# One query product for two attention heads, score products of two tiles interleaved, and new instruction orders in a graph attention stage

## The chip, the cores and the metric

The kernel runs on one core of a Trainium2 chip. The metric is the device time of one execution, in microseconds (us). TensorE multiplies matrices and transposes into PSUM; VectorE, ScalarE and GpSimd work on elements; SyncE issues the DMAs. Each engine takes its instructions in the order written and waits on semaphores.

## The reference

The network is four residual layers on x of 8 batches x 1024 nodes x 64 channels. All but the first are left as they are. The first is graph attention with 8 heads and an output layer of the same kind:

```python
def gat_layer(x, graph, W, b):
    h = x @ W
    s = jnp.einsum('bnd,bmd->bnm', h, h) * graph
    s = jnp.where(s == 0.0, NEG_INF, s)
    a = jax.nn.softmax(s, axis=2)
    return jnp.einsum('bnm,bmd->bnd', a, h) + b
heads = jax.vmap(lambda W, b: gat_layer(flow_x, graph, W, b))(Wh, bh)
cat = jnp.moveaxis(heads, 0, 2).reshape(B, N, H * D)
x = jax.nn.leaky_relu(cat, negative_slope=0.01)
out = gat_layer(x, graph, W_out, b_out)
return jax.nn.leaky_relu(out, negative_slope=0.01)
```

`graph` is the 1024 x 1024 adjacency matrix of zeros and ones, `W` of a head is 64 x 128.

## The kernel before

`attention_stream` computes this layer; `late_layers` the other three, behind it. The work is cut into 72 units: 64 (batch, head) pairs, and one output unit per batch. A unit has eight score tiles of 128 nodes x 1024 nodes, handled two to a period, so four periods `j` = 0 to 3 per unit and 288 periods `p` in all. The two tiles of a period are called early and late.

Scores use the Gram matrix of a head, W Wᵀ (64 x 64): the query is `gram` times x transposed, and a tile of scores is (query tile)ᵀ times x transposed. `x_t` holds x transposed with nodes 0 to 511 on partitions 0 to 63 and nodes 512 to 1023 on partitions 64 to 127, and `q` holds the query of all 1024 nodes twice, on either half of the partitions. For that `gram` holds the Gram matrix twice side by side, and `query` (L283) makes two products, one for each half of the array's rows, which ScalarE copies into `q` (L554). `score` (L311) makes two products per tile, one per half of the nodes; the two slots of the PSUM tensor `S` belong to the late and the early tile.

A tile then goes through these steps:
- VectorE multiplies the scores with the graph into SBUF (`product`, L427), which frees the slot of `S` (semaphore `taken`).
- The floor, -1e16 where the product is zero, is made by VectorE for the early tile (`flooring`, L432) and by GpSimd for the late one (L663). VectorE adds it and takes the row maximum in one instruction (`maximum`, L440, CUSTOM_DVE_ANT_0 in the trace).
- ScalarE takes the exponential with row sums (`exponent`, L544).
- TensorE transposes the tile in eight blocks (`turn_tile`, L325) into two of three rotating PSUM banks (`turn`); ScalarE copies them to `weights_t` (`take_turned`, L551).
- In the next unit TensorE multiplies the weights with x (`mixing`, L348), a quarter per period.

After that, for a head: VectorE scales the mixture (`take_mixed`, L456), TensorE multiplies it with W (`back`, L359), ScalarE adds bias and leak into `cat` (L574), TensorE multiplies with the head's rows of W_out (`out`, L373), and VectorE adds this into `sums` (`add_heads`, L467). Side work has fixed periods: x transposed for the next batch (`turn_x`, L298) and its copy in j = 0, the next unit's query in j = 1, `back` in j = 2, `out` in j = 3. The banks of `turn` are handed out beforehand in the order in which TensorE fills them (`take_banks`).

The order on each engine is written by hand in a loop over `p`. TensorE: mixing, output product, transposes of the late tile of p-2 and of the early tile of p-1, scores of p+1, side work. VectorE: late product of p, late maximum of p-1, early product of p, floor, head's sum, early maximum of p, reciprocal, mixture. ScalarE: side copies, late copies of p-2, late exponential of p-1, early copies of p-1, early exponential of p. An output unit scores with `sums` in place of x, and its query is `sums` copied to both halves by a product with a shifted identity (L292).

Of the kernel before, what the change touches and what calls it, by code (L numbers as in the profile page):

```python
# [25 lines left out]
P = 128  # L26
# [6 lines left out]
HALF = N // 2  # L33
PAIRS = B // 2
# [77 lines left out]
def attention_stream(nc, k, x, adj, Wh, bh, W_out, b_out, x_cur, weights_t):  # L112
# [23 lines left out]

    def tile_of(t):
        p = t // 2
        return p // STEPS_IN, 2 * (p % STEPS_IN) + (1 - t % 2)
# [10 lines left out]
    def side_work(p):  # L150
# [5 lines left out]
        if j == 1 and kind(u + 1):  # L156
            return "query", u + 1
# [15 lines left out]
    take_banks(("x_t", 0), 1)  # L173
    take_banks(("query", 0), 2)
    for p in range(END):
        if out_unit(p) is not None:
            take_banks(("out", out_unit(p)), 1)
# [6 lines left out]
        if name:  # L184
            take_banks((name, u), 1 if name in ("x_t", "values") else 2)

    with ExitStack() as local:
# [11 lines left out]
        gram, head_b = sb("gram", [P, HEADS, P]), sb("head_b", [P, HEADS])  # L199
        bias = sb("bias", [P, C])  # L200
        x_t = sb("x_t", [P, 2, HALF])
        sums = sb("sums", [P, 4, HALF])
        q = sb("q", [P, 2, N])
# [9 lines left out]
        paired = sb("paired", [P, TPH, 2, C])  # L213
# [59 lines left out]
        def _(pe):  # L273
# [5 lines left out]
            def query(u):  # L279
                xs = x_t[:, batch(u) % 2, :] if kind(u) == HEAD else sums[:, batch(u) % 4, :]  # L280
                if kind(u) == HEAD:
                    wait_taken(pe, "x_t", units.index((HEAD, batch(u), 0)), 0)
                    pe.wait_ge(grams_in, 2)  # L283
                else:
                    wait_taken(pe, "out", units.index((HEAD, batch(u), HEADS - 1)), 0)
                for half in range(2):
                    rows = slice(half * C, (half + 1) * C)
                    bank, full = bank_for("query", u, half)
                    if kind(u) == HEAD:
                        pe.matmul(bank, gram[rows, units[u][2], :], xs[rows, :], start=True, stop=True).then_inc(full, 1)  # L290
                    else:
                        pe.matmul(bank, k[f"dup{half}"][:, :], xs, start=True, stop=True).then_inc(full, 1)  # L292
# [14 lines left out]
            def score(t):  # L307
                u, i = tile_of(t)
                slot, n = t % 2, t // 2
# [1213 lines left out]
```

## Time and profile before

| what | value |
|---|---|
| time, median of 3 runs (range) | 2667.16 us (2665.2 to 2668.3) |
| the profiled execution: its time, its span | 2667.97 us, 2666.2 us |
| busy, share of the span: TensorE, VectorE, ScalarE, GpSimd | 96%, 79%, 64%, 53% |
| mean granted clock of TensorE | 0.986 |

The times above are of whole executions; the span is what the profiler recorded, from the first instruction to the last. Busy shares are means over the whole span, in which the attention stage takes about the first 1890 us and the later layers the rest. In the rows, L numbers are lines of this kernel, `st_` marks buffers of the attention stage, PE is TensorE, DVE VectorE, ACT ScalarE and POOL GpSimd. A matmul's start is recorded and its end modelled.

### The profile page before, as it was taken

The numbers are of one execution on the slowest core, as the hardware profiler recorded it, in microseconds if no ns is written. First come the engines' busy times: TensorE is split into PE (matmuls) and PEld (weight loads), VectorE is DVE, ScalarE is ACT, GpSimd is POOL, SyncE is SP. The second block draws the span as 40 slices with busy tenths as digits, with TensorE's granted clock in tenths as the row PEclk, the third lists the DMA queues.
The fourth block names the chain that finished last, engine by engine and source line by source line (L and its number), as shares of the span: only waits on it lengthen the run. The fifth ranks groups of instructions, "written<-read, shape, count | busy, mean of one in ns | idle before, by whom it ended". The sixth has DMA issues, their size and how long they took to land. (4 is left out here: it accounts for less than half of the span.)

```text
span 2666.2 us, 37522 instructions
## 1 busy us (share of the span) xinstructions
PE 2564.8 (96%) x13403; PEld 1311.1 (49%) x13403; DVE 2096.7 (79%) x3205; ACT 1703.1 (64%) x3108; POOL 1412.1 (53%) x382
## 2 busy tenths in 40 slices
PE   7999999999999999999999999999899999999885
PEld 4454555555555545554554545455434445444454
DVE  7988889889889888988989889888373556457357
ACT  5777777777777777777777777777201134344476
POOL 6776777777667677776767767666420100000100
PEclk9999999999999999999999999999899999999898
DMA  4000000000000000000000000000100000000000
GB/s 111 9 13 13 9 9 9 13 9 9 13 9 9 13 9 9 9 13 13 9 13 9 13 13 9 13 9 1 28 1 1 0 1 1 5 5 5 5 5 13
DMA packets 106636, 30.48 MB, mean 11 GB/s; under 512 B 96150, under 2 KB 97238, under 8 KB 106454
## 3 DMA queue, kind: packets, MB, share of 16 engines
q1 hardware_dynamic: 106454, 28.08, 5.4%
q8 instruction: 111, 1.82, 0.4%
q14 instruction: 71, 0.58, 0.1%
HBM read 25.70 MB, written 2.36 MB: 11 GB/s over the span
## 5 line engine op out<-in xcount | busy, mean ns | idle before, releaser
L663 POOL TENSOR_SCALAR st_floor_l<-st_tiles 128x1024 bf16<-128x1024 f32 x288 | 1305.7, 4534 | 523.6 <-DVE st_tiles L427 523.6
L551 ACT ACTIVATE turned<-st_turn 128x512 f32<-128x512 f32 x1152 | 625.2, 599 | 422.9 <-PE st_turn L325 422.8
L427 DVE TENSOR_TENSOR st_tiles<-st_S,graph 128x1024 f32<-128x1024 f32 x576 | 703.6, 1222 | 164.9 <-PE st_S L316 162.8
L544 ACT ACTIVATE st_tiles<-st_tiles,st_neg_max 128x1024 f32<-128x1024 f32 x576 | 667.1, 1158 | 10.7 <-DVE st_neg_max L440 10.4
L325 PEld LDWEIGHTS st_turn<-ident,st_tiles 128*128 128x128 f32 x4608 | 493.3, 141 | 257.4 <-issue 129.6
L325 PE MATMUL st_turn<-ident,st_tiles 128*128 128x128 f32 x4608 | 579.2, 278 | 5.7 <-ACT st_tiles L544 4.6
L316 PE MATMUL st_S<-st_x_t,st_q 64*128 64x512 f32 x2048 | 510.1, 615 | 1.9 <-ACT st_q L557 1.2
L348 PE MATMUL st_mix<-turned,x_cur 128*64 128x512 f32 x2048 | 495.9, 605 | 0.0
L440 DVE CUSTOM_DVE_ANT_0 st_tiles<-st_tiles,st_floor_e 128x1024 f32<-128x1024 f32 x288 | 352.7, 1225 | 7.6
L440 DVE CUSTOM_DVE_ANT_0 st_tiles<-st_tiles,st_floor_l 128x1024 f32<-128x1024 f32 x288 | 351.2, 1219 | 0.0
L348 PEld LDWEIGHTS st_mix<-turned,x_cur 128*64 128x64 f32 x2048 | 124.2, 136 | 329.8 <-issue 287.1
L1169 DVE SCALAR_TENSOR_TENSOR x_cur<-la_wide,la_emb,x_cur 128x128 f32<-128x128 f32 x512 | 178.8, 351 | 106.7 <-PE la_wide L943 90.2
L316 PEld LDWEIGHTS st_S<-st_x_t,st_q 64*128 64x128 f32 x2048 | 176.1, 186 | 168.3 <-issue 148.1
L432 DVE TENSOR_SCALAR st_floor_e<-st_tiles 128x1024 bf16<-128x1024 f32 x288 | 199.8, 694 | 9.6
L943 PE MATMUL la_wide<-la_w,la_order 64*128 64x512 f32 x768 | 181.0, 605 | 3.7 <-DVE x_cur L1169 3.1
L961 PE MATMUL la_thin<-turned,la_v 128*128 128x512 f32 x384 | 174.2, 607 | 2.0 <-DVE la_v L1184 2.0
L1467 POOL COPY la_odd<-graph 64x512 f32<-64x512 f32 x16 | 13.5, 844 | 301.2 <-ACT graph L1335 300.7
L1451 POOL COPY la_v<-x_cur 128x1024 f32<-128x1024 f32 x4 | 4.1, 1037 | 236.7 <-DVE x_cur L1119 236.7
L1323 ACT ACTIVATE la_even<-la_thin 64x512 f32<-64x512 f32 x24 | 14.2, 592 | 175.2 <-PE la_thin L961 175.2
L961 PEld LDWEIGHTS la_thin<-turned,la_v 128*128 128x128 f32 x384 | 72.6, 194 | 96.9 <-issue 93.2
L544 ACT ACTIVATION_READ_ACCUMULATOR st_tiles<-st_tiles,st_neg_max 128x1 f32 x576 | 120.0, 208 | 0.0
L943 PEld LDWEIGHTS la_wide<-la_w,la_order 64*128 64x128 f32 x768 | 69.3, 186 | 91.3 <-issue 77.6
(172 smaller groups left out, 2172.7 us busy)
## 6 DMA issues: line engine op xcount, KB each, us to landing
st_scale<-st_scratch SPq DMA_DIRECT2D x128, 128.0 KB, 3.7
graph<-in_adj SPq DMA_DIRECT2D x8, 512.0 KB, 8.7
x_cur<-in_x SPq DMA_DIRECT2D x8, 256.0 KB, 5.0
out<-x_cur SPq DMA_DIRECT2D x8, 256.0 KB, 2.6
la_w<-in_L_gnn_weight SPq DMA_DIRECT2D x6, 256.0 KB, 4.4
st_scratch<-st_row_inv SPq DMA_DIRECT2D x64, 4.0 KB
st_head_w<-in_L_gnn_Wh SPq DMA_DIRECT2D x2, 256.0 KB, 4.0
st_out_w<-in_L_gnn_W_out SPq DMA_DIRECT2D x1, 256.0 KB, 10.8
```

Of the source, the lines that this page charges most:

```text
L316: last = pe.matmul(S[:, slot, at(0, half, HALF)], q[rows, u % 2, at(0, i, P)], xs[rows, :], start=True, stop=True)
L325: last = pe.transpose(bank[:, at(0, j, P)], tiles[:, t % RING, at(0, g * TPH + j, P)], k["ident"][:, :])
L348: last = pe.matmul(mix[half * C:(half + 1) * C, :], value, weights_t[:, u % 2, m, at(0, half, HALF)], start=m == 0, stop=m == NT - 1)
L427: dve.tensor_tensor(tiles[:, t % RING, :], S[:, slot, :], k["graph"][:, i, :], ALU.mult).then_inc(taken[slot], 1)
L432: dve.tensor_scalar(floor_e[:, p % 2, :], tiles[:, early(p) % RING, :], 0.0, NEG_HEADS, ALU.is_equal, ALU.mult).then_inc(floor_e_in, 1)
L440: dve.tensor_tensor_reduce(tiles[:, t % RING, :], tiles[:, t % RING, :], floor[:, p % 2, :], -1.0, BIG, ALU.add, ALU.min, neg_max[:, u % 4 ...
L544: act.activation(tiles[:, t % RING, :], tiles[:, t % RING, :], ACT.Exp, bias=neg_max[:, u % 4, i:i + 1], scale=-1.0, accum_out=row_sum[:, ...
L551: act.activation(weights_t[:, u % 2, g * TPH:(g + 1) * TPH, at(0, i, P)], bank.rearrange("p (t n) -> p t n", t=TPH), ACT.Copy).then_inc(fr ...
L663: pool.tensor_scalar(floor_l[:, p % 2, :], tiles[:, late(p) % RING, :], 0.0, NEG_HEADS, ALU.is_equal, ALU.mult).then_inc(floor_l_in, 1)
L943: last = pe.matmul(bank[:, q, :], orders[order][rows, at(0, t, P)], w[rows, order, at(0, d_half, HALF)], start=order == 0, stop=order == O ...
L961: last = pe.matmul(bank, v[:, m, 0:P], graph_t[:, m, at(0, half, HALF)], start=m == 0, stop=m == NT - 1)
L1169: last = dve.scalar_tensor_tensor(out=acc, in0=banks[:, :, at(0, j, C)], scalar=emb[:, t, d:d + 1], in1=acc, op0=ALU.mult, op1=ALU.add)
```

## The change

- One query product pair serves two heads. `x_t` holds all 1024 nodes on both halves of the partitions; `gram` holds the Gram matrices of two heads side by side, in the other order on the lower rows. The product for nodes 0 to 511 gives the even head's query on partitions 0 to 63 and the odd head's on 64 to 127, the one for nodes 512 to 1023 the reverse. A query is made in front of even heads (and output units) only.
- The two tiles of a period are now tile j and tile j+4. One of them is scored on the upper, the other on the lower 64 rows of the array, and their products alternate. The first of them waits until both slots of `S` are free.
- For this, x is transposed in eight blocks instead of four per batch, from a copy that GpSimd makes with each x twice. `gram` is filled by eight smaller copies. An output unit's query copy goes into `x_t`, and its scores use `sums` as the tile side.
- The head's output product is issued at the end of its period, behind the scores, and added by VectorE in the next period between the two products.
- VectorE's order is late product, (head's sum), early product, (mixture), floor, late maximum of p-1, early maximum. ScalarE makes both pairs of copies first and then both exponentials.

```diff
 def tile_of(t):
     p = t // 2
-    return p // STEPS_IN, 2 * (p % STEPS_IN) + (1 - t % 2)
+    return p // STEPS_IN, p % STEPS_IN + TPH * half_of(p // STEPS_IN, t % 2)
...
-        if j == 1 and kind(u + 1):
+        if j == 1 and (kind(u + 1) == OUTPUT or kind(u + 1) == HEAD and units[u + 1][2] % 2 == 0):
             return "query", u + 1
...
             def query(u):
-                xs = x_t[:, batch(u) % 2, :] if kind(u) == HEAD else sums[:, batch(u) % 4, :]
                 if kind(u) == HEAD:
-                    wait_taken(pe, "x_t", units.index((HEAD, batch(u), 0)), 0)
-                    pe.wait_ge(grams_in, 2)
+                    for half in range(2):
+                        wait_taken(pe, "x_t", units.index((HEAD, batch(u), 0)), half)
+                    pe.wait_ge(grams_in, 8)
+                    for half in range(2):
+                        rows = slice(half * C, (half + 1) * C)
+                        bank, full = bank_for("query", u, half)
+                        pe.matmul(bank, gram[rows, units[u][2] // 2].rearrange("p a c -> p (a c)"),
+                                  x_t[rows, batch(u) % 2, at(0, half, HALF)], start=True, stop=True).then_inc(full, 1)
...
             def turn_x(u):
                 pe.wait_ge(paired_in, batch(u) + 1)
-                bank, full = bank_for("x_t", u, 0)
-                for t in range(TPH):
-                    last = pe.transpose(bank[:, at(0, t, P)], paired[:, t].rearrange("p a c -> p (a c)"), k["ident"][:, :])
-                last.then_inc(full, 1)
+                for half in range(2):
+                    bank, full = bank_for("x_t", u, half)
+                    for t in range(TPH):
+                        last = pe.transpose(bank[:, at(0, t, P)], paired[:, half * TPH + t].rearrange("p a c -> p (a c)"),
+                                            k["ident"][:, :])
+                    last.then_inc(full, 1)
...
-            def score(t):
...
+            def score(p):
+                u, j = p // STEPS_IN, p % STEPS_IN
...
+                for side in range(2):
+                    wait_count(pe, taken[side], p)
+                for half in range(2):
+                    for side in range(2):
+                        rows = slice(side * C, (side + 1) * C)
+                        own = (q[rows, duo(u) % 2, half_of(u, side), at(0, j, P)] if kind(u) == HEAD
+                               else sums[rows, batch(u) % 4, at(0, j, P)])
+                        last = pe.matmul(S[:, side, at(0, half, HALF)], own, x_t[rows, batch(u) % 2, at(0, half, HALF)],
+                                         start=True, stop=True)
+                        if half:
+                            last.then_inc(scored[side], 1)
...
             for p in range(END):
                 u, part = mix_part(p)
                 if u is not None:
                     mixing(u, part)
-                if out_unit(p) is not None:
-                    out(out_unit(p))
                 for t in (late(p - 2), early(p - 1)):
                     if 0 <= t < 2 * TOTAL:
                         turn_tile(t)
                 if p + 1 < TOTAL:
-                    score(late(p + 1))
-                    score(early(p + 1))
+                    score(p + 1)
...
+                if out_unit(p) is not None:
+                    out(out_unit(p))
...
                 dve.wait_ge(grams_mm, g + 1)
-                dve.tensor_copy(gram[:, 4 * g:4 * g + 4, :],
-                                S[:, g, HALF:N].rearrange("p (h d) -> p h d", h=4)).then_inc(grams_in, 1)
+                for side in range(2):
+                    rows = slice(side * C, (side + 1) * C)
+                    grams = S[rows, g, HALF:HALF + 4 * C].rearrange("p (k a c) -> p k a c", k=2, a=2)
+                    for a in range(2):
+                        dve.tensor_copy(gram[rows, 2 * g:2 * g + 2, a, :], grams[:, :, a ^ side, :]).then_inc(grams_in, 1)
             for p in range(END):
                 u, j = p // STEPS_IN, p % STEPS_IN
                 if p < TOTAL:
                     product(late(p))
+                if out_unit(p - 1) is not None:
+                    add_heads(out_unit(p - 1))
+                if p < TOTAL:
+                    product(early(p))
+                if j == 1 and kind(u - 2):
+                    take_mixed(u - 2)
+                if p < TOTAL:
+                    flooring(p)
+                if j == 3 and kind(u - 2) == OUTPUT:
+                    take_output(u - 2)
                 if 1 <= p <= TOTAL:
                     maximum(late(p - 1))
-                if p < TOTAL:
-                    product(early(p))
-                if j == 3 and kind(u - 2) == OUTPUT:
-                    take_output(u - 2)
-                if p < TOTAL:
-                    flooring(p)
-                if j == 3 and kind(u - 2) == HEAD:
-                    add_heads(u - 2)
                 if p < TOTAL:
                     maximum(early(p))
                 if j == 1 and kind(u - 1):
                     inverse(u - 1)
-                if j == 1 and kind(u - 2):
-                    take_mixed(u - 2)
...
                 if 0 <= late(p - 2) < 2 * TOTAL:
                     take_turned(late(p - 2))
+                if 0 <= early(p - 1) < 2 * TOTAL:
+                    take_turned(early(p - 1))
                 if 0 <= late(p - 1) < 2 * TOTAL:
                     exponent(late(p - 1))
-                if 0 <= early(p - 1) < 2 * TOTAL:
-                    take_turned(early(p - 1))
                 if p < TOTAL:
                     exponent(early(p))
...
-                pool.tensor_copy(paired.rearrange("p t a c -> p a t c"),
-                                 x_cur[:, :, b, :].rearrange("p (a t) c -> p a t c", a=2)).then_inc(paired_in, 1)
+                pool.tensor_copy(paired[:, :, :, :], x_cur[:, :, b, :].unsqueeze(2).broadcast_to([P, NT, 2, C])).then_inc(paired_in, 1)
```

## Rows read from the trace of the kernel before

**Rows 1.** Busy time by stretch (columns: stretch, its length, engines, clock, DMA)
```profile
500.00:1000.00 500.00, 500.00 (x2754) 253.13 (x2753) 446.30 (x607) 379.22 (x704) 359.52 (x85) 1.00 0.06 10
```

**Rows 2.** Timeline of TensorE, 1020 to 1037 us (start, length, line, operation)
```profile
1020.62 1.99 PE L316 MATMUL st_S<-st_x_t,st_q 64*128 64x512 f32 x8
1022.44 1.02 PE L290 MATMUL st_turn<-st_x_t,st_gram 64*128 64x512 f32 x4
1023.40 1.94 PE L348 MATMUL st_mix<-turned,st_values 128*64 128x512 f32 x8
1025.27 2.01 PE L325 MATMUL st_turn<-ident,st_tiles 128*128 128x128 f32 x16
1027.20 1.99 PE L316 MATMUL st_S<-st_x_t,st_q 64*128 64x512 f32 x8
1029.02 1.02 PE L359 MATMUL st_turn<-st_mixed,st_head_w 64*128 64x512 f32 x4
1029.98 1.94 PE L348 MATMUL st_mix<-turned,st_values 128*64 128x512 f32 x8
1031.74 1.03 PE L373 MATMUL st_turn<-st_cat,st_out_w 128*64 128x512 f32 x4
1032.70 2.02 PE L325 MATMUL st_turn<-ident,st_tiles 128*128 128x128 f32 x16
1034.65 1.99 PE L316 MATMUL st_S<-st_x_t,st_q 64*128 64x512 f32 x8
1036.57 1.94 PE L348 MATMUL st_mix<-turned,st_values 128*64 128x512 f32 x8
```

**Rows 3.** Timeline of VectorE in the first periods, before any mixing
```profile
27.99 1.22 DVE L427 TENSOR_TENSOR st_tiles<-st_S,graph 128x1024 f32<-128x1024 f32 x1
...
30.27 1.22 DVE L427 TENSOR_TENSOR st_tiles<-st_S,graph 128x1024 f32<-128x1024 f32 x1
31.52 0.69 DVE L432 TENSOR_SCALAR st_floor_e<-st_tiles 128x1024 bf16<-128x1024 f32 x1
32.25 1.22 DVE L440 CUSTOM_DVE_ANT_0 st_tiles<-st_tiles,st_floor_e 128x1024 f32<-128x1024 f32 x1
...
33.40 1.22 DVE L427 TENSOR_TENSOR st_tiles<-st_S,graph 128x1024 f32<-128x1024 f32 x1
```

**Rows 4.** Groups of instructions by line, VectorE, 0 to 1900 us
```profile
L456 DVE TENSOR_TENSOR st_mixed<-st_mix,st_scale 128x512 f32<-128x512 f32 x64 | 41.0, 641 | 0.0
L467 DVE TENSOR_TENSOR st_sums<-st_sums,st_turn 128x512 f32<-128x512 f32 x56 | 38.6, 689 | 11.9 <-PE st_turn L373 11.3 <-issue 0.6
```

**Rows 5.** The page's costliest groups (busy us, mean ns; idle before, its releaser)
```profile
L663 POOL TENSOR_SCALAR st_floor_l<-st_tiles 128x1024 bf16<-128x1024 f32 x288 | 1305.7, 4534 | 523.6 <-DVE st_tiles L427 523.6
L551 ACT ACTIVATE turned<-st_turn 128x512 f32<-128x512 f32 x1152 | 625.2, 599 | 422.9 <-PE st_turn L325 422.8
...
L544 ACT ACTIVATE st_tiles<-st_tiles,st_neg_max 128x1024 f32<-128x1024 f32 x576 | 667.1, 1158 | 10.7 <-DVE st_neg_max L440 10.4
```

**Rows 6.** Timeline of TensorE where x of batch 7 is transposed
```profile
1526.92 0.66 PE L298 MATMUL st_turn<-ident,st_paired 128*128 128x128 f32 x4
1527.51 1.94 PE L348 MATMUL st_mix<-turned,x_cur 128*64 128x512 f32 x8
```

**Rows 7.** Timeline of all engines at the start
```profile
9.23 0.61 POOL L652 COPY st_paired<-x_cur 128x512 f32<-128x512 f32 x1 [7.75 <-DMA x_cur<-in_x]
...
18.32 2.35 DVE L427 TENSOR_TENSOR st_tiles<-st_S,graph 128x1024 f32<-128x1024 f32 x2 [3.67 <-PE st_S L316]
19.63 3.65 POOL L663 TENSOR_SCALAR st_floor_l<-st_tiles 128x1024 bf16<-128x1024 f32 x1 [9.79 <-DVE st_tiles L427]
```

**Rows 8.** Timeline of all engines in the stage's last periods
```profile
1854.72 1.23 DVE L440 CUSTOM_DVE_ANT_0 st_tiles<-st_tiles,st_floor_e 128x1024 f32<-128x1024 f32 x1
...
1855.74 1.35 POOL L639 TENSOR_TENSOR st_y<-st_y,st_bias 128x512 f32<-128x512 f32 x1
...
1855.87 2.30 DVE L440 CUSTOM_DVE_ANT_0 st_tiles<-st_tiles,st_floor_l 128x1024 f32<-128x1024 f32 x1
```

More of the change, by code:

```diff
@@ L33 @@
 HALF = N // 2
+QUARTER = N // 4
 PAIRS = B // 2
@@ L135, in late, with half_of, duo @@
         return 2 * p + 1
+    def half_of(u, side):
+        return side ^ (units[u][2] % 2 if kind(u) == HEAD else 0)
+    def duo(u):
+        return heads_before[u] // 2
     def tile_of(t):
         p = t // 2
-        return p // STEPS_IN, 2 * (p % STEPS_IN) + (1 - t % 2)
+        return p // STEPS_IN, p % STEPS_IN + TPH * half_of(p // STEPS_IN, t % 2)
     turn_uses, turn_places = [0, 0, 0], {}
@@ L184, in attention_stream @@
         if name:
-            take_banks((name, u), 1 if name in ("x_t", "values") else 2)
+            take_banks((name, u), 1 if name == "values" else 2)
+        if out_unit(p) is not None:
+            take_banks(("out", out_unit(p)), 1)
     with ExitStack() as local:
@@ L305, in turn_sums @@
                 last.then_inc(full, 1)
-            def score(t):
-                u, i = tile_of(t)
-                slot, n = t % 2, t // 2
-                xs = x_t[:, batch(u) % 2, :] if kind(u) == HEAD else sums[:, batch(u) % 4, :]
+            def score(p):
+                u, j = p // STEPS_IN, p % STEPS_IN
                 for half in range(2):
-                    wait_taken(pe, "query", u, half)
-                wait_count(pe, taken[slot], n)
+                    wait_taken(pe, "query", u - 1 if kind(u) == HEAD and units[u][2] % 2 and kind(u - 1) == HEAD else
+                               u - 2 if kind(u) == HEAD and units[u][2] % 2 else u, half)
+                for side in range(2):
+                    wait_count(pe, taken[side], p)
                 for half in range(2):
-                    rows = slice(half * C, (half + 1) * C)
-                    last = pe.matmul(S[:, slot, at(0, half, HALF)], q[rows, u % 2, at(0, i, P)], xs[rows, :],
-                                     start=True, stop=True)
-                last.then_inc(scored[slot], 1)
+                    for side in range(2):
[6 more added lines that the diff above has]
+                            last.then_inc(scored[side], 1)
             def turn_tile(t):
@@ L390, in _ @@
             query(0)
-            score(late(0))
-            score(early(0))
+            score(0)
             for p in range(END):
@@ L415, in _ @@
                     query(u)
+                if out_unit(p) is not None:
+                    out(out_unit(p))
         @block.vector
@@ L679, in late_layers @@
     RING = 4
-    QUARTER = 2 * P
     def pair_at(period, lag):
```

35 lines of the change are left out of this document (16 added, 19 removed).

## The prediction

> **What bounds the kernel now.** I read the table of stretches first. In the middle of the attention stage TensorE is busy for 500.00 of 500.00 us at a granted clock of 1.00, VectorE for 446.30, ScalarE for 379.22, GpSimd for 359.52 [rows 1]. A busy TensorE may hide short stalls, so its timeline comes next, read by start-to-start steps, because ends are modelled [rows 2]. One period of the loop is sixteen transposes, four score products and a part of the mixing: transposes to scores 1.93 us (1025.27 to 1027.20), scores to mixing 1.92 (1034.65 to 1036.57), mixing to transposes 1.87 (1023.40 to 1025.27), together 5.72. The reader is to see that a kind of step has the same length wherever it comes back: nothing there waits for another engine. Side work adds to that: scores to query 1.82 and query to mixing 0.96, against 1.92 without it, so a query costs 0.86; the back-product of a head the same (1.82, 0.96); its output product 1.76 + 0.96 - 1.87 = 0.85. A unit (one head, four periods) takes 4 x 5.72 + 2 x 0.86 + 0.85 = 25.45 us.
>
> VectorE is the runner-up. At the start, before there is any mixing, it runs without a gap and sets the pace: product and older maximum 2.28 us (27.99 to 30.27), product 1.25, floor 0.73, maximum 1.15, in all 5.41 from 27.99 to 33.40 [rows 3]. With 0.64 per unit for taking the mixture and 0.69 for adding the head's output [rows 4] that is 4 x 5.41 + 1.33 = 23.0 us, 2.45 below TensorE. ScalarE stands idle for 422.9 us in front of its 1152 copies of turned tiles, four to a period, so 1.5 us per period, waiting for TensorE; GpSimd's floor takes 4.53 us of a period and waits for VectorE [rows 5].
>
> **The change part by part.** What shortens TensorE's row of steps shortens the run, as long as the others keep up.
>
> *Query for two heads.* 64 queries of heads become 32. Each one removed takes its 0.86 us off TensorE, since mixing then follows the scores directly, the 1.92 step. The one for the second head falls into the start, where VectorE sets the pace, and saves nothing. 31 x 0.86 = 26.7 us. Its two ScalarE copies go too; that engine is no bound: 0. The saving is 0 only if TensorE is not the limit, against rows 1 and 2.
>
> *x turned for both halves of the array.* Eight transposes for four, in each of 7 batches inside the stage. Four cost 0.59 now (1526.92 to 1527.51) [rows 6]; four more are a quarter of the 1.93 step, 0.48. 7 x 0.48 = +3.4 us, bounds 0 and 7 x 0.59 = 4.1. The second copy on ScalarE lies in its 1.5 us of waiting, GpSimd's longer copy in its wait for VectorE.
>
> *Scores side by side.* Still four products with four weight loads, alternating between the upper and the lower 64 rows, as now: 1.92 stays. But both tiles must have been taken out of PSUM before the first product may start, where each slot had its own wait. Queued behind that wait on TensorE are side work, mixing and all later transposes, and so ScalarE's copies. Counted from the end of one period's scores, VectorE has done both products after 1.14 + 1.25 = 2.4 us (3.1 where the head's sum now stands between them); TensorE comes back after mixing and transposes, 1.87 + 1.93 = 3.8, or 4.7 where output, back or query lie in front. The head's sum falls in a window with the output product in it. At least 1.3 us to spare: 0.
>
> *New order on VectorE and ScalarE.* The same instructions, so 23.0 us per unit again, against a new mean of 25.45 - 0.43 = 25.02. The heaviest window, with the mixture, has 6.05 us of work in a plain 5.72; the 0.3 by which VectorE is then late is inside the 1.3 and is made good in the next windows with side work. After the scores the older maximum ends at 1.14 + 1.25 + 0.73 + 1.14 = 4.3 us, the younger at 5.4, the exponentials (1.16 us each [rows 5] and a short read) near 5.6 and 6.9. TensorE wants these tiles at 3.8 + 1.92 + 1.87 = 7.6 and one later. ScalarE has four copies of 0.60, two exponentials and at most two side copies, 5.9 us and the reads, in a window of 5.72 + 0.86 = 6.58: about 0.5 us to spare, the shortest cover. Where it is gone TensorE stalls by what is missing. I take 0.
>
> *Output product behind the scores.* It stood between mixing and transposes, now between scores (64 rows) and mixing (64 columns). A change of array form shows as 0.10 us (scores to query 1.82, to mixing 1.92; mixing to output 1.76, to transposes 1.87) [rows 2]; there are as many of them in either place. 0, with 64 x 0.10 = 6.4 us either way as bounds.
>
> *Start and end.* The pairing copy of 0.61 us [rows 7] has twice the elements, four more transposes are 0.48, so 1.1 later; the Gram products have half the columns and may give up to 1 of it back. Eight small copies stand for two of 128x512 (0.69, the form in rows 4): between -0.5 and 8 x 0.69 - 1.4 = +4.1; a quarter of the elements each is nearer to the low end, 0.3. VectorE's first product, which at 18.32 waits for the scores [rows 7], now waits for four products instead of two, half of 1.92. Sum +1.4, bounds 0 and 5.5. The graph tiles, now wanted in the order 4, 0, 5, 1, are loaded as before, and today it is TensorE that the first product waits for: 0. The stage's end and the later layers: 0.
>
> **Sum.** -26.7 + 3.4 + 1.4 = -21.9 us. The profiled execution took 2667.97 us with a span of 2666.2; 2667.97 - 21.9 = 2646.1. It lies 0.81 above the median of the runs, 2667.16, so I forecast 2645.3 us. With the start and the x transposes at their lower bounds it is 2640.5, at their upper ones 2650; part of the output product's bounds stretches this to 2639 and 2653.
>
> **Rivals.**
>
> *A dearer pair of maxima (slower).* In the new order two maxima follow each other on VectorE in every period. The stage's end has one such pair today, and there the second takes 2.30 us, not 1.22 [rows 8]. Were that the price of the pair, 1.08, a VectorE unit is 4 x (5.41 + 1.08) + 1.33 = 27.3 us against 25.45 now: 72 x 1.85 = +133 us, 2800. VectorE becomes the bound from (25.02 - 23.0) / 4 = 0.5 us per pair on, and from 0.6 the run is slower than before. Against it: GpSimd's addition of the bias ran from 1855.74 for 1.35 us, and the maximum that started in it at 1855.87 ended at 1858.17, 1.08 us behind that addition; it looks held by GpSimd, not by its forerunner, and that addition comes only 8 times in the run. Chance 0.08.
>
> *GpSimd's floor stretched (slower).* The other way round, VectorE may hold GpSimd: floor, maximum and maximum now run without a break beside GpSimd's floor. Its first one, beside one VectorE floor and one maximum, took 3.65 us [rows 7]; the usual one, which starts just behind an older maximum, 4.53 [rows 5]. The new place starts behind a product, which would make it 3.65 again; with 1.22 more for a second maximum on top of 4.53 it is 5.75, still below the mean period of 25.02 / 4 = 6.26. It decides only above that; with both maxima on top (6.97) the run would be 288 x (6.97 - 6.36) = 176 us longer, 2843. Chance 0.02.
> The Trainium skill (GPSIMD Engine Reference, section Key points) says that GpSimd shares its access to SBUF with VectorE and contends with VectorE instructions that have two SBUF inputs, which speaks against this order. By that rule alone floor and maxima would hold each other in every period and the 2843 stand; the trace agrees where an addition on GpSimd meets a maximum (2.30 us), not where the floor does, as the maxima beside it stay at 1.22.
>
> *Part given back.* The covers are short: if in one window of each unit VectorE or ScalarE is 0.15 us later than TensorE can bear, 72 x 0.15 = 11 us return: 2656, between 2650 and 2662. For it: the common wait for both slots, and 0.5 us as shortest cover. Against: each step of TensorE is at its least today although such waits are there. Chance 0.12.
>
> *It does nothing.* TensorE only looks full, and the query filled a gap: 2667. Against: the way from scores to mixing takes 1.92 without a query and 2.78 with one. Chance 0.04.
>
> **How the numbers follow.** Forecast 0.74, own range 2639 to 2653. Range for 8 in 10: this and the greater part of the partial case, 2639 to 2657; left out are the rest of that case, no gain, and the two slower ones. About 0.2% (5.3 us) is what a measurement of this kernel can tell from no change. Faster: 0.74 + 0.12 = 0.86; same 0.04; slower 0.08 + 0.02 = 0.10.
>
> **What would show it.** Right: TensorE at 100% in the middle stretch, steps of 1.92 from scores to mixing where every second query stood, 0.59 grown to 1.07 at the x transposes, output to mixing near 0.86, and maxima side by side at 1.22. Wrong: transposes or scores on TensorE with gaps, released by ScalarE or VectorE; a mean period above 6.3 us; a second maximum over 1.7 us; VectorE at 100% instead of TensorE.

## The result, and the profile after

The changed kernel takes 2648.77 us (median of 4 runs, 2648.19 to 2649.41) against 2667.73 us for the kernel before in the same comparison (2665.2 to 2668.74): ratio 0.993, 95% interval 0.9913 to 0.9948. That is 19.0 us less; the forecast was 21.9 less and 2645.3 us, so the time lies 3.5 us above it and inside the range. The profiled execution took 2649.41 us with a span of 2647.6 us, 18.6 shorter than the span before.

First the table of stretches of the changed kernel, for the middle of the stage, with the columns of [rows 1]:

```profile
500.00:1000.00 500.00, 500.00 (x2772) 250.63 (x2770) 443.63 (x615) 378.35 (x699) 298.82 (x85) 1.00 0.06 10
```

TensorE is still full and its clock whole, and VectorE is still second. GpSimd has 61 us less to do than in [rows 1], though its instructions are the same there; that is taken up below.

TensorE's timeline of the changed kernel, five periods:

```profile
1006.23 1.99 PE L329 MATMUL st_S<-st_x_t,st_q 64*128 64x512 f32 x8
1008.15 1.94 PE L362 MATMUL st_mix<-turned,x_cur 128*64 128x512 f32 x8
1010.02 2.00 PE L339 MATMUL st_turn<-ident,st_tiles 128*128 128x128 f32 x16
1011.94 1.99 PE L329 MATMUL st_S<-st_x_t,st_q 64*128 64x512 f32 x8
1013.76 1.02 PE L294 MATMUL st_turn<-st_x_t,st_gram 64*128 64x512 f32 x4
1014.72 1.94 PE L362 MATMUL st_mix<-turned,st_values 128*64 128x512 f32 x8
1016.59 2.00 PE L339 MATMUL st_turn<-ident,st_tiles 128*128 128x128 f32 x16
1018.52 1.99 PE L329 MATMUL st_S<-st_x_t,st_q 64*128 64x512 f32 x8
1020.34 1.02 PE L373 MATMUL st_turn<-st_mixed,st_head_w 64*128 64x512 f32 x4
1021.30 1.94 PE L362 MATMUL st_mix<-turned,st_values 128*64 128x512 f32 x8
1023.16 2.00 PE L339 MATMUL st_turn<-ident,st_tiles 128*128 128x128 f32 x16
1025.10 1.99 PE L329 MATMUL st_S<-st_x_t,st_q 64*128 64x512 f32 x8
1027.02 1.08 PE L387 MATMUL st_turn<-st_cat,st_out_w 128*64 128x512 f32 x4
1027.92 1.89 PE L362 MATMUL st_mix<-turned,st_values 128*64 128x512 f32 x8
1029.74 2.00 PE L339 MATMUL st_turn<-ident,st_tiles 128*128 128x128 f32 x16
```

Read from start to start, as in [rows 2]: scores to mixing 1.92 (1006.23 to 1008.15), mixing to transposes 1.87, transposes to scores 1.92. The plain period is the old one. A query still costs 1.82 + 0.96 - 1.92 = 0.86 where there is one (1011.94 to 1014.72). The output product now stands between scores and mixing (1025.10, 1027.02, 1027.92, 1029.74): 1.92 + 0.90 + 1.82 = 4.64, the sum that mixing, output product and transposes had in [rows 2], 1.92 + 1.76 + 0.96. The two changes of array form have moved and are still two.

The x transposes of batch 7 in the changed kernel, to be held against [rows 6]:

```profile
1510.06 1.09 PE L307 MATMUL st_turn<-ident,st_paired 128*128 128x128 f32 x8
1511.09 1.94 PE L362 MATMUL st_mix<-turned,x_cur 128*64 128x512 f32 x8
```

Eight take 1.03 to the next instruction where four took 0.59: +0.44.

VectorE in the changed kernel, one period in the ramp before the first mixing, to be held against [rows 3]:

```profile
28.19 2.36 DVE L439 TENSOR_TENSOR st_tiles<-st_S,graph 128x1024 f32<-128x1024 f32 x2 [2.09 <-PE st_S L329]
30.58 0.69 DVE L444 TENSOR_SCALAR st_floor_e<-st_tiles 128x1024 bf16<-128x1024 f32 x1
31.19 1.22 DVE L452 CUSTOM_DVE_ANT_0 st_tiles<-st_tiles,st_floor_l 128x1024 f32<-128x1024 f32 x1
...
32.33 1.22 DVE L452 CUSTOM_DVE_ANT_0 st_tiles<-st_tiles,st_floor_e 128x1024 f32<-128x1024 f32 x1
...
33.48 2.35 DVE L439 TENSOR_TENSOR st_tiles<-st_S,graph 128x1024 f32<-128x1024 f32 x2
```

From products to products 5.29 us, against 5.41 in [rows 3]. The two maxima stand side by side and take 1.22 each, 1.14 and 1.15 from start to start. The old order's step of 0.73 from floor to maximum is now 0.61.

The costliest group of the changed kernel's page, GpSimd's floor, with the columns of [rows 5]:

```profile
L681 POOL TENSOR_SCALAR st_floor_l<-st_tiles 128x1024 bf16<-128x1024 f32 x288 | 1045.5, 3630 | 746.4 <-DVE st_tiles L439 746.4
```

3.63 us instead of 4.53: it starts behind a product now.

Where the 18.6 us of the two spans lie, from start to start on TensorE. Up to the first mixing the changed kernel is 4.9 us later. From the first scores behind that mixing to the stage's last scores (this is what "the stage" means in the experiments) it is 25.0 us shorter: 61 periods with a query of 6.58 us each (401.3) have become 30 (197.3) and the 31 others plain ones of 5.72, which is 26.7 less; 7 periods with x transposes went from 6.31 to 6.74, 3.1 more; the 64 back-products and 64 output products, together in one period before (64 x 7.45, with 64 plain periods beside them) and now in two (128 x 6.58), give 1.0 less; and the plain periods 0.4 less in all (5.718 to 5.714 on average). The late layers, whose code is the same, are 1.4 us longer (776.2 to 777.6).

### The profile page after: what moved, and what is told of

Read it like the earlier page. It is cut to its first block and busy times, and to the rows that moved or that the text cites. A ratio compares the mean times of both kernels' runs of the same rounds, so it can differ in the third digit from the quotient of the medians.

```text
span 2647.6 us, 37278 instructions
## 1 busy us (share of the span) xinstructions
PE 2544.5 (96%) x13307; PEld 1290.0 (49%) x13307; DVE 2066.3 (78%) x3211; ACT 1680.7 (63%) x3052; POOL 1170.4 (44%) x382
## 3 DMA queue, kind: packets, MB, share of 16 engines
q8 instruction: 111, 1.82, 0.4%
## 5 line engine op out<-in xcount | busy, mean ns | idle before, releaser
L681 POOL TENSOR_SCALAR st_floor_l<-st_tiles 128x1024 bf16<-128x1024 f32 x288 | 1045.5, 3630 | 746.4 <-DVE st_tiles L439 746.4
L566 ACT ACTIVATE turned<-st_turn 128x512 f32<-128x512 f32 x1152 | 595.2, 603 | 409.0 <-PE st_turn L339 408.9
L439 DVE TENSOR_TENSOR st_tiles<-st_S,graph 128x1024 f32<-128x1024 f32 x576 | 680.7, 1214 | 195.2 <-PE st_S L329 195.2
```

What stands on the lines that cost most here:

```text
L439: dve.tensor_tensor(tiles[:, t % RING, :], S[:, slot, :], k["graph"][:, i, :], ALU.mult).then_inc(taken[slot], 1)
L566: act.activation(weights_t[:, u % 2, g * TPH:(g + 1) * TPH, at(0, i, P)], bank.rearrange("p (t n) -> p t n", t=TPH), ACT.Copy).then_inc(fr ...
L681: pool.tensor_scalar(floor_l[:, p % 2, :], tiles[:, late(p) % RING, :], 0.0, NEG_HEADS, ALU.is_equal, ALU.mult).then_inc(floor_l_in, 1)
```

## The experiments

Each kernel differs from the changed kernel (*orders_only* from the kernel before) by the diff shown. Ratios are to the kernel before, run beside it.

**query_each.** A query is made for every head again. The one for an odd head is written to a buffer that nothing reads, so the work (two products, two ScalarE copies) returns and nothing else changes.

```diff
-        if j == 1 and (kind(u + 1) == OUTPUT or kind(u + 1) == HEAD and units[u + 1][2] % 2 == 0):
+        if j == 1 and kind(u + 1):
...
+                        place = spare_q if units[u][2] % 2 else q[:, duo(u) % 2]
```

> The changed kernel with a query product pair in front of every odd head as well; its two ScalarE copies go into a spare buffer that nothing reads. Theory (TensorE is the bound and the removed queries are the whole gain): 31 more queries of 0.86 us inside the stage, +26.7 us against the changed kernel, about 2675 us, which is some 8 us slower than the kernel before, because the x transposes and the start remain. Rival (the gain came from the new orders or the scores side by side): within 5 us of the changed kernel, 2649 to 2654.

2677.36 us, ratio 1.0028 (1.0019 to 1.0037): 28.6 above the changed kernel. In its profile there are 61 periods of 6.58 us with a query again (401.4 us), and the stage takes 1797.5 us instead of 1770.2, +27.3 (31 x 0.86 = 26.7). The whole gain is the products that are no longer issued.

**out_old.** The output product goes back to its place between mixing and transposes. Its bank is then wanted again by the transposes that follow, so the head's sum moves too, behind the floor of the same period.

```diff
                     mixing(u, part)
+                if out_unit(p) is not None:
+                    out(out_unit(p))
                 for t in (late(p - 2), early(p - 1)):
...
-                if out_unit(p) is not None:
-                    out(out_unit(p))
...
-                if out_unit(p - 1) is not None:
-                    add_heads(out_unit(p - 1))
...
+                if out_unit(p) is not None:
+                    add_heads(out_unit(p))
```

> The changed kernel with the head's output product back between mixing and transposes and its sum on VectorE behind the floor of the same period. Theory of the record (the place of the product is neutral, the number of changes of array form is the same): 2649 within 3 us. Rival: the PSUM bank of the product is wanted again by the fourth transposed block group 1.87 + 0.96 + 3 x 0.48 = 4.3 us after the scores, while the sum behind two products and the floor ends at 1.14 + 1.25 + 0.73 + 0.6 = 3.7 us and later where VectorE is late; a stall of 0 to 0.3 us per head, up to 19 us, 2649 to 2668.

2651.34 us, ratio 0.9931 (0.9919 to 0.9944). The stage takes 1771.3 instead of 1770.2: 64 periods of 7.45 and 158 plain ones of 5.72. The place is worth 1.1 us there. Another 2.1 lie ahead of the first mixing in its profile, where no output product has run, so the 2.6 by which the medians differ are not shown to be the price of the place.

**orders_only.** The kernel before with nothing but the new orders on VectorE and ScalarE.

```diff
-                if 1 <= p <= TOTAL:
-                    maximum(late(p - 1))
...
+                if j == 1 and kind(u - 2):
+                    take_mixed(u - 2)
+                if p < TOTAL:
+                    flooring(p)
+                if j == 3 and kind(u - 2) == OUTPUT:
+                    take_output(u - 2)
+                if 1 <= p <= TOTAL:
+                    maximum(late(p - 1))
...
-                if 0 <= late(p - 1) < 2 * TOTAL:
-                    exponent(late(p - 1))
...
+                if 0 <= late(p - 1) < 2 * TOTAL:
+                    exponent(late(p - 1))
```

> The kernel before with the new orders on VectorE and ScalarE alone; queries, scores and output product as before (the head's sum stands between the products of its own period and the floor). Theory (TensorE is the bound; orders move work inside covers): the same as the kernel before, 2667 within 4 us. Rival (the orders themselves bring the gain): 2650 or less.

2668.37 us, ratio 0.9996 (0.9987 to 1.0005). Alone the orders change nothing that can be measured.

**both_old.** The changed kernel with both old orders: the older maximum between the two products, the floor behind the head's sum, and ScalarE's late exponential in front of the early copies.

```diff
-                if out_unit(p - 1) is not None:
-                    add_heads(out_unit(p - 1))
+                if 1 <= p <= TOTAL:
+                    maximum(late(p - 1))
                 if p < TOTAL:
                     product(early(p))
...
+                if out_unit(p - 1) is not None:
+                    add_heads(out_unit(p - 1))
...
-                if 0 <= early(p - 1) < 2 * TOTAL:
-                    take_turned(early(p - 1))
                 if 0 <= late(p - 1) < 2 * TOTAL:
                     exponent(late(p - 1))
+                if 0 <= early(p - 1) < 2 * TOTAL:
+                    take_turned(early(p - 1))
```

> The changed kernel with VectorE's and ScalarE's orders of before (older maximum between the two products, each copy pair followed by its exponential; the head's sum in the next period but behind both products). Theory of the record (these orders only move work inside covers): the same as the changed kernel, 2649 within 3 us. Rival (the joint wait of the scores for both slots needs the new VectorE order): with a maximum between the products both slots are free only 1.14 + 1.14 + 1.25 = 3.5 us after the scores, against 3.8 us at which TensorE comes back; in the window after the mixture, where VectorE is 0.3 us and more late, TensorE stalls, some 0.2 to 0.6 us in each of 72 units: 14 to 43 us slower than the changed kernel, 2663 to 2692.

2727.05 us, ratio 1.0217 (1.0203 to 1.0231): 78 us above the changed kernel and more than the range given. TensorE's timeline of it, around an output product (in brackets: idle before, and its releaser):

```profile
1123.75 1.09 PE L339 MATMUL st_turn<-ident,st_tiles 128*128 128x128 f32 x8
1125.41 1.06 PE L339 MATMUL st_turn<-ident,st_tiles 128*128 128x128 f32 x8 [0.56 <-DVE st_sums L479]
```

And its middle stretch in the table of stretches:

```profile
500.00:1000.00 500.00, 486.00 (x2669) 246.18 (x2668) 433.55 (x592) 363.69 (x673) 351.76 (x83) 1.00 0.06 10
```

The second half of the transposes waits for the head's sum. The output product holds one of three rotating banks, the sum that frees it now stands behind product, maximum and product, and the transposes need that bank. Periods with an output product take 7.30 instead of 6.58 (64 x 0.72 = 46 us); plain ones lose another 25 together, and 4 lie ahead of the first mixing. VectorE itself is less busy than in the changed kernel (433.55).

**max_between.** Only the older maximum goes back between the two products.

```diff
+                if 1 <= p <= TOTAL:
+                    maximum(late(p - 1))
                 if p < TOTAL:
                     product(early(p))
...
-                if 1 <= p <= TOTAL:
-                    maximum(late(p - 1))
```

> The changed kernel with the older maximum back between the two products on VectorE, all else (the head's sum behind the first product, ScalarE's order) as changed. The run with both orders of before lost 73 us in the stage: 64 x 0.72 = 46 in the windows with an output product and 25 in the plain ones. Theory (two waits: the joint wait for both score slots in plain windows, the head's sum behind both products in the others): here the first loss stays for every plain window and the second goes: 20 to 35 us slower than the changed kernel, 2669 to 2684. Rival (ScalarE's order made the loss): as fast as the changed kernel, 2649 within 3.

2692.95 us, ratio 1.0089 (1.0075 to 1.0103): +44. One line of TensorE shows the place, in an output unit:

```profile
1005.54 1.99 PE L329 MATMUL st_S<-st_x_t,st_sums 64*128 64x512 f32 x8 [0.23 <-DVE st_tiles L439]
```

The scores wait for the second product. The direction was right, the size too small, and the theory held in part only. The plain periods lose 11.9 us in all, not 25. The periods with an output product, whose loss was to go, are 0.31 longer each (64 x 0.31 = 19.8 us). Five periods with an output unit's back-product lose 5.4 together, and 5.0 lie ahead of the first mixing. The timeline of all engines in a period with an output product shows one more wait:

```profile
664.48 3.63 POOL L681 TENSOR_SCALAR st_floor_l<-st_tiles 128x1024 bf16<-128x1024 f32 x1 [2.07 <-DVE st_tiles L439]
...
664.90 1.69 DVE L452 CUSTOM_DVE_ANT_0 st_tiles<-st_tiles,st_floor_l 128x1024 f32<-128x1024 f32 x1
...
666.52 1.21 DVE L439 TENSOR_TENSOR st_tiles<-st_S,graph 128x1024 f32<-128x1024 f32 x1
...
667.99 1.99 PE L329 MATMUL st_S<-st_x_t,st_q 64*128 64x512 f32 x8 [0.24 <-DVE st_tiles L439]
```

With the head's sum in front of it, the maximum starts 0.42 us behind the start of GpSimd's floor, and in all 64 of these periods it takes 1.69 us or 1.68 instead of 1.22. The second product and the scores come behind it. These 0.47 us are more than the 0.31 that such a period loses. That the floor holds the maximum is read from these times; no run moves the floor alone.

**act_old.** Only ScalarE's old order: the late exponential in front of the early copies.

```diff
-                if 0 <= early(p - 1) < 2 * TOTAL:
-                    take_turned(early(p - 1))
                 if 0 <= late(p - 1) < 2 * TOTAL:
                     exponent(late(p - 1))
+                if 0 <= early(p - 1) < 2 * TOTAL:
+                    take_turned(early(p - 1))
```

> The changed kernel with ScalarE's order of before alone (each pair of copies followed by its exponential). Theory (ScalarE has half a microsecond and more to spare in each window, in either order): the same as the changed kernel, 2649 within 3 us. Rival (the older maximum now comes 4.3 us after the scores, so an exponential that waits for it holds up the copies of the early tile behind it and with them the banks that TensorE wants): plain windows longer by 0.1 to 0.5 us, 2660 to 2720.

2704.75 us, ratio 1.0133 (1.012 to 1.0147): +56. The theory, that this order is free, fell. Here the middle stretch does not help: it shows TensorE 499.90 of 500 busy. Only start-to-start steps show the loss. ScalarE's timeline of this kernel:

```profile
1024.04 1.15 ACT L559 ACTIVATE st_tiles<-st_tiles,st_neg_max 128x1024 f32<-128x1024 f32 x1 [0.76 <-DVE st_neg_max L452]
...
1025.18 1.06 ACT L566 ACTIVATE turned<-st_turn 128x512 f32<-128x512 f32 x2
```

TensorE's over the same microseconds:

```profile
1023.43 1.99 PE L329 MATMUL st_S<-st_x_t,st_sums 64*128 64x512 f32 x8
1025.25 1.69 PE L373 MATMUL st_turn<-st_mixed,st_head_w 64*128 64x512 f32 x4
```

ScalarE waits 0.76 us for the older maximum, which the new VectorE order makes later, and behind that waiting exponential stand the two copies that free the banks. TensorE's back-product needs such a bank: 1.69 us instead of 1.02. Its busy time is drawn through the stall, so a busy share of 100% hid 0.67 us here. The 30 periods with a query take 7.61 on average instead of 6.58 (+31 us in all), those with a back-product lose 20 us, and the plain ones stay at 5.72. In *both_old* ScalarE has this same order, but the older maximum is early again, and there the periods with a query and with a back-product are at 6.58: the order costs only beside the later maximum.

**dve_more.** A copy of 128x512 on VectorE, which nothing reads, behind the younger maximum of each period.

```diff
                     maximum(early(p))
+                    dve.tensor_copy(spare[:, :], k["graph"][:, 0, 0:HALF])
```

> The changed kernel with one more VectorE copy of 128x512 from SBUF to SBUF, some 0.37 us by half of its 128x1024 floor, behind the younger maximum in each period; nothing reads it. Theory of the record (VectorE has about half a microsecond per period to spare): its period becomes 5.28 + 0.37 = 5.65, still below 5.72; no more than 4 us longer in the stage, and 7 x 0.37 = 2.6 us at the start, 2650 to 2656. Rival (the covers are used up, as the runs with one old order suggest, where a fraction of a microsecond cost 40 us and more): 20 us longer or more.

2654.67 us, ratio 0.9956 (0.9943 to 0.9968), 5.4 above the changed kernel measured beside it (*changed_again*, below). Its middle stretch:

```profile
500.00:1000.00 500.00, 499.48 (x2758) 249.64 (x2758) 473.43 (x693) 379.43 (x697) 297.14 (x86) 1.00 0.06 10
```

The copy takes 0.42 us in 269 of the 288 periods and more in the others, 140 us of VectorE in all, and the stage grows by 2.8 us; in the ramp, which VectorE paces, a period is 5.62 instead of 5.28. So VectorE's spare time is real, at that place in the order.

**start_busy, start_full, gram_wide, changed_again.** These concern the 4.9 us ahead of the first mixing. TensorE's timeline of the changed kernel there:

```profile
15.27 1.46 PE L294 MATMUL st_turn<-st_x_t,st_gram 64*128 64x512 f32 x4 [1.35 <-DVE st_gram L524]
17.93 3.78 PE L329 MATMUL st_S<-st_x_t,st_q 64*128 64x512 f32 x8 [1.20 <-ACT st_q L573]
24.36 3.78 PE L329 MATMUL st_S<-st_x_t,st_q 64*128 64x512 f32 x8 [2.65 <-DVE st_tiles L439]
...
30.80 1.99 PE L329 MATMUL st_S<-st_x_t,st_q 64*128 64x512 f32 x8 [0.91 <-DVE st_tiles L439]
```

The table of stretches of the changed kernel over the same time (the last column but two is the granted clock):

```profile
10.00:18.00 8.00, 5.45 (x30) 4.22 (x29) 2.61 (x9) 2.28 (x4) 0.00 (x0) 0.87 1.03 410
18.00:24.00 6.00, 3.71 (x8) 1.16 (x8) 2.25 (x2) 0.00 (x0) 0.93 (x1) 0.50 0.76 143
24.00:30.00 6.00, 5.53 (x16) 2.84 (x16) 3.85 (x6) 1.91 (x4) 3.22 (x2) 0.53 1.06 217
```

The same stretches of the kernel before:

```profile
10.00:18.00 8.00, 5.89 (x28) 4.60 (x30) 1.76 (x3) 1.69 (x3) 0.00 (x0) 1.00 1.03 411
18.00:24.00 6.00, 3.40 (x15) 0.89 (x11) 5.62 (x7) 1.24 (x2) 3.77 (x2) 1.00 0.84 167
24.00:30.00 6.00, 4.84 (x25) 2.46 (x26) 5.93 (x8) 4.10 (x8) 5.13 (x2) 1.00 1.11 209
```

The granted clock falls to 0.50, the 1.2 GHz level, and the first two groups of scores take 3.78 us where later ones take 1.99; before, it stayed at 1.00. Ahead of the fall TensorE has the Gram products, 64 columns wide instead of 128 (a part of the change that the list of changes does not name), and a pause of 1.35 us; the pauses of 1.20 and 2.65 us follow. *start_busy* puts one product of 512 columns, whose output nothing reads, on either side of the first query; *start_full* adds three more around the first periods; *start_full_again* is the same kernel once more; *gram_wide* makes the Gram products 128 columns wide as before, and copies the half that is wanted; *changed_again* is the changed kernel itself.

```diff
+            pe.matmul(mix[:, :], k["ident"][:, :], head_w[:, 0:4, :].rearrange("p h d -> p (h d)"), start=True, stop=True)
             query(0)
+            pe.matmul(mix[:, :], k["ident"][:, :], head_w[:, 4:8, :].rearrange("p h d -> p (h d)"), start=True, stop=True)
             score(0)
```
```diff
-                last = pe.matmul(S[:, h // 4, HALF + (h % 4) * C:HALF + (h % 4 + 1) * C], wt[:, h, :], wt[:, h, 0:C],
+                last = pe.matmul(S[:, h // 4, HALF + (h % 4) * P:HALF + (h % 4 + 1) * P], wt[:, h, :], wt[:, h, :],
```

> The changed kernel with two more 512-column products on TensorE in its two pauses at the start (behind the Gram products, behind the first query), into the mixing bank, which the first mixing overwrites. Theory (the start lost 3.4 us because the granted clock was 0.50 from 18 to 30 us, after pauses of 1.35 and 1.20 us): the clock stays at 1.00, the first two groups of scores take 1.99 instead of 3.78 us, and the run is 3 to 4 us shorter, 2645. Rival (the clock falls there whatever TensorE does in the pauses, or the added products delay the query): no shorter, 2649 to 2651, first scores still 3.78 us.

> The changed kernel with products of 512 columns in TensorE's pauses at the start, into the mixing bank: one behind the Gram products, one behind the first query, two behind the first scores and one in front of the third. With the first two alone the first scores took 1.99 us but the second group still 3.68, at a clock of 0.83 to 0.89 from 18 to 30 us, and 2646.1 was measured. Theory (each pause at the start costs clock): clock 1.00 to 30 us, second scores 1.99 us, 1.5 to 2 us less than that run, 2644. Rival (the added products delay the second scores by as much): 2646 to 2648.

> The changed kernel once more, unaltered, so that the start's variants below have it beside them. Expected: 18 to 21 us below the kernel before, ratio 0.992 to 0.9935, clock near 0.5 from 18 to 30 us, first two score groups 3.78 us each.

> The kernel with all five filling products at the start, once more beside the changed kernel. In its first profile the clock was 1.00 up to 30 us and the first mixing began at 50.38 us instead of 54.70. Theory (the lower clock at the start is the larger part of the 3.5 us by which the start was costed too low): 3 to 4.5 us shorter than the changed kernel of this set. Rival (what the start gains is lost elsewhere, or does not stand out from the spread): within 1 us of it.

> The changed kernel with the Gram products of 128 columns again (as before the change; the right half is not read). Theory (the narrower Gram products, 2.4 instead of 3.1 us, leave TensorE with too little work in front of its pause of 1.35 us, and that starts the fall of the clock): clock 1.00 up to 18 us, first scores 1.99 us; the clock may still fall in the later pause of 2.65 us, as in the run with two filling products. 1 to 3 us shorter than the changed kernel. Rival (the pauses alone decide): first scores 3.78 us as before, same time or up to 0.7 us longer.

| kernel | us (range) | ratio (95%) | clock, 10-18 / 18-24 / 24-30 us |
|---|---|---|---|
| start_busy | 2646.12 (2645.5 to 2648.56) | 0.9913 (0.9899 to 0.9926) | 1.00 / 0.83 / 0.89 |
| start_full | 2648.01 (2645.53 to 2648.41) | 0.9921 (0.9907 to 0.9934) | 1.00 / 1.00 / 1.00 |
| changed_again | 2649.25 (2648.72 to 2650.83) | 0.9938 (0.9924 to 0.9951) | 0.82 / 0.68 / 0.72 |
| start_full_again | 2647.26 (2645.41 to 2648.0) | 0.9925 (0.9913 to 0.9938) | 1.00 / 1.00 / 1.00 |
| gram_wide | 2646.55 (2645.38 to 2648.24) | 0.9925 (0.9913 to 0.9937) | 1.00 / 0.94 / 0.77 |

TensorE's timeline of *gram_wide* at the same place:

```profile
17.68 1.99 PE L329 MATMUL st_S<-st_x_t,st_q 64*128 64x512 f32 x8 [1.23 <-ACT st_q L573]
22.33 2.83 PE L329 MATMUL st_S<-st_x_t,st_q 64*128 64x512 f32 x8 [2.66 <-DVE st_tiles L439]
```

The first scores are back at 1.99, the second still pay a part behind the same pause. In all eight profiles of kernels with the changed start (64 columns, no added product) the first group of scores takes 3.70 to 3.79 us; in the four with added products or 128 columns it takes 1.99. The width alone does not decide it: *orders_only*, which has the start of the kernel before and its 128 columns, takes 3.54 for the first group at a clock of 0.85 from 18 to 24 us, and its first mixing starts at 49.76, no later than that of the kernel before (49.78). The clock column has a limit, too: in *out_old* it says 1.00 for all three stretches, while the first two groups of scores take 3.79 us each. The durations are the surer sign.

With *start_full* the clock stays at 1.00 and the first mixing starts at 50.38 and 50.63 us in its two profiles, instead of 54.70 and 54.02 in those of the changed kernel. In the times *start_full_again* is 2.0 us below *changed_again*, measured beside it, where its profile shows 3.3 in the span (2643.6 against 2646.9), and *gram_wide* is 2.7 below. The ranges of either do not touch that of *changed_again*, though the intervals of the ratios overlap. In the profiles the excess at the start is thus for the larger part the clock's; of it the times show 2.0 to 2.7 us. Some expectations missed. *start_full* kept the clock as expected but took 1.9 us more than *start_busy* (ratio 0.9921 against 0.9913), not 1.5 to 2 less. *start_full_again* gained 2.0, between its theory (3 to 4.5) and its rival (within 1). *start_busy* brought back the first group of scores but not the second (3.68). In *changed_again* the second group took 3.01, not 3.78. These versions beat both kernels, by some 2 us over the changed one; which of the three is best can't be told from these runs.

## Why the prediction was right, and where its sizes were off

**What bounds the kernel.** Right: TensorE's row of steps set the time, each removed query gave its 0.86, and *query_each* takes all of it back.

**x transposes.** Forecast +3.4, measured +3.1 (7 x 0.44).

**Output product.** Forecast 0 with 6.4 either way; measured 1.0 less, and *out_old* differs by 1.1 in the stage.

**Pair of maxima, GpSimd's floor.** Neither slower rival came: of 576 maxima the means are 1.22 in either place, and the floor takes 3.63, as the second rival's own text had it for the new place (3.65). The one long maximum of [rows 8] is there again, at the stage's end, in the changed kernel's timeline of all engines:

```profile
1835.52 1.22 DVE L452 CUSTOM_DVE_ANT_0 st_tiles<-st_tiles,st_floor_e 128x1024 f32<-128x1024 f32 x1
1835.62 2.26 POOL L658 TENSOR_TENSOR st_y<-st_y,st_bias 128x512 f32<-128x512 f32 x1
...
1836.67 2.30 DVE L452 CUSTOM_DVE_ANT_0 st_tiles<-st_tiles,st_floor_l 128x1024 f32<-128x1024 f32 x1
```

It ends at 1838.97, 1.09 behind GpSimd's addition (1837.88), as it did before (1.08). By the rule of the Trainium skill that GpSimd contends with two-input VectorE instructions (GPSIMD Engine Reference, section Key points) every maximum beside the floor should show this. In the changed kernel the trace agrees for the addition alone: every maximum beside the floor starts 1.7 us or more behind the floor's start, and these take 1.21 to 1.23. In *max_between* it agrees for the 64 that start 0.42 behind (1.69 us).

**Orders, 0.** Right as a term and as covers of the new orders, which held: no window is longer than its steps. But the prediction treated the orders as neutral on either engine, and that is only so on the kernel before (*orders_only*). Beside side-by-side scores the gain depends on them: with the older maximum back in its place the kernel is 44 us slower, with ScalarE's old order 56, with both old orders 78, all three slower than the kernel before. The losses don't add: ScalarE's comes from the later maximum (*act_old*). My rival "part given back" was worked out by the load of an engine, 0.5 us of cover in a window. What the experiments show to be dear is what stands in front of the instruction that frees a PSUM slot or bank: *dve_more* adds 0.42 us behind that point in every period for 2.8 us in the stage.

**Start, +1.4: the term that was mis-sized.** It measured 4.9, inside the bounds given, 0 and 5.5 (their own terms add up to 0.6 and 6.2). Of the 4.9 us, 0.8 had come by the first scores (17.15 before, 17.93 after). The step was costed by the work added to each engine, at full clock. The rows show TensorE at the 1.2 GHz level there instead, and the experiments that keep the clock up take 4.3 us (54.70 to 50.38) or 3.4 (54.02 to 50.63) of the start away. The Trainium skill (TensorE: Matmul & The Clock Gate, section What's actually happening) says that the gate goes by how busy TensorE has recently been, and that one kernel runs more or fewer of its first products at the lower clock from run to run. That agrees with 0.50 and 0.68 in the same stretch (18 to 24 us) of two executions of the changed kernel. Why the first scores come at the lower clock in every profile behind the 64-column Gram products stays open.

**Late layers, 0.** They measured +1.4 in one pair of profiles, with unchanged code. Over the fourteen profiles on record these layers, the same in all, take 774.9 to 778.9 us, so 1.4 says nothing of the change.

**Where luck had a part.** The time lies 3.5 us above the forecast, as much as the start was mis-sized. That the two agree is chance: the x transposes (-0.3), the output and back-products (-1.0), the plain periods (-0.4) and what follows the stage's last scores (+1.6) were off as well, and nearly cancel.

## What to carry to other kernels

Where an engine is 100% busy, read its steps from start to start, kind by kind: what is taken out of that row is the gain, and a stall shows only there (0.67 us inside a "busy" back-product). When a change merges waits, write down for every rotating buffer which instruction frees it and what stands in front of that instruction, and put the freeing ones first; what comes behind them is nearly free as long as the engine has time to spare (here 0.42 us a period). Look at the granted clock in the first microseconds too: here the narrower Gram products cost more than they saved (2.7 us between *gram_wide* and *changed_again*).

## What the runs showed of the hardware that was not expected

- At the start the clock was granted at 0.50 and 0.53 between 18 and 30 us, and a group of scores took 3.78 us instead of 1.99; 128 columns instead of 64 in sixteen earlier products brought the first group back to 1.99 in *gram_wide*, though with as many columns it took 3.54 in *orders_only*.
- GpSimd's floor takes 3.63 us in the changed kernel, where it starts beside a product. It took 4.53 in the kernel before [rows 5], where it starts 0.17 us behind the start of a maximum (1023.46 against 1023.29 in its trace): 0.90 per instruction of the same form. A maximum that starts 0.42 behind the start of the floor takes 1.69 (*max_between*), one that starts 1.69 behind it 1.22 (1021.89 and 1023.58 in the changed kernel).
- GpSimd's addition of the bias takes 2.26 us where it starts 0.10 behind the start of a maximum, and 1.35 in [rows 8], where it starts 1.02 behind one's; the maximum that follows is held 1.08 to 1.09 beyond its end either time.
- VectorE's step from its floor to the maximum behind it is 0.61 us when that maximum is of the older tile and 0.73 when it takes the floor just made [rows 3].
